# A middle table summed between the small picks, with a ring of four PSUM banks for the picks

**Profiler page.** How to read it: one execution, slowest core, us unless ns; L and a number is a source line. 1 busy time by engine, 2 the same in 40 slices (tenths; PEclk the granted TensorE clock), 3 DMA queues, 4 the chain that set the end, 5 groups by cost and what they waited for, 6 DMA issues and landing times.

```text
span 183.6 us, 3228 instructions
## 1 busy us (share of the span) xinstructions
PE 151.2 (82%) x1200; PEld 92.8 (51%) x1200; DVE 132.3 (72%) x373; ACT 75.0 (41%) x139; POOL 96.6 (53%) x106
## 2 busy tenths in 40 slices
PE   0189699996398998997974699979996999869992
PEld 0026124874385453534453365865575757654581
DVE  2699995379777999979999376488756688164433
ACT  2169998586132575555320224322432123111400
POOL 2620747810005878778778777777777777400000
PEclk9999755899659999999999699999999999988999
DMA  4999999999999479951131111111111111100000
GB/s 160 412 407 423 422 399 385 402 375 305 313 258 214 88 237 374 347 197 29 24 88 29 21 30 32 21 29 21 32 29 23 29 31 22 21 0 0 0 0 2
DMA packets 6878, 28.60 MB, mean 156 GB/s; under 512 B 2192, under 2 KB 2800, under 8 KB 5200
## 3 DMA queue, kind: packets, MB, share of 16 engines
q1 hardware_dynamic: 3024, 21.58, 30.0%
q0 software_dynamic: 3616, 6.36, 16.7%
q10 hardware_dynamic: 224, 0.47, 0.8%
HBM read 28.40 MB, written 0.01 MB: 155 GB/s over the span
## 4 chain that ended last, share of the span: by engine, by line
PE 41%; POOL 25%; issue 11%; DVE 10%; ACT 6%; DMA 5%; POOLq 1%; SPq 0%; DVEq 0%; ACTq 0%
PE psH L854 14%; PE psH L867 8%; POOL feat_rows L358 8%; POOL slots L358 7%; POOL prods L358 7%; PE psD L780 7%; PE psL L803 6%; ACT area L426 3%; DMA q_sb<-in_qconst 3%; POOL rows L358 2%; PE psD L784 2%; DMA prods<-in_big,ids_sb 2%; PE psZ L831 2%; DVE prods L558 1%; PE psL L817 1%
## 5 line engine op out<-in xcount | busy, mean ns | idle before, releaser
L854 PE MATMUL psH<-mask_z,w_sb 128*128 128x512 f32 x128 | 61.3, 609 | 0.0
L358 POOL DMA_INDIRECT rows<-in_big,ids_sb x32 | 31.5, 984 | 41.4 <-PE psL L803 19.1
L854 PEld LDWEIGHTS psH<-mask_z,w_sb 128*128 128x128 f32 x128 | 24.4, 197 | 22.9 <-issue 18.9
L358 POOL DMA_INDIRECT slots<-in_big,ids_sb x32 | 30.7, 958 | 9.7 <-issue 9.4
L867 PE MATMUL psH<-w_sb,lot 128*128 128x256 f32 x128 | 30.3, 389 | 0.0
L867 PEld LDWEIGHTS psH<-w_sb,lot 128*128 128x128 f32 x128 | 24.2, 194 | 3.6 <-issue 0.5
L485 ACT ACTIVATE lot<-lot 128x512 f32<-128x512 f32 (+1 forms) x20 | 10.5, 544 | 31.7 <-DVE lot L686 31.7
L780 PE MATMUL psD<-featAT,hotc_sb 96*128 96x512 bf16 x44 | 19.4, 546 | 3.3 <-ACT mask_z L426 1.5
L453 ACT ACTIVATE mask_z<-psZ 128x512 f32<-128x512 f32 x16 | 9.5, 594 | 29.9 <-PE psZ L831 25.4
L686 DVE TENSOR_TENSOR lot<-psH,lot 128x512 f32<-128x512 f32 (+1 forms) x20 | 11.3, 583 | 14.1 <-PE psH L854 14.1
L575 DVE TENSOR_REDUCE msums<-slots 128x49 f32<-128x3136 f32 x6 | 20.4, 3413 | 0.0
(11 more groups left out here) (66 smaller groups left out, 235.1 us busy)
## 6 DMA issues: line engine op xcount, KB each, us to landing
slots<-in_mid SPq DMA_DIRECT2D x8, 1568.0 KB, 23.8
lot<-in_small SPq DMA_DIRECT2D x4, 1568.0 KB, 13.5
slots<-in_mid POOLq DMA_DIRECT2D x2, 1568.0 KB, 23.5
w_sb<-in_w SPq DMA_DIRECT2D x1, 1024.0 KB
rows<-in_big,ids_sb POOLq DMA_INDIRECT x32, 6.0
w_sb<-in_w SPq DMA_DIRECT2D x1, 512.0 KB
slots<-in_big,ids_sb POOLq DMA_INDIRECT x32, 2.5
hotc_sb<-in_hotc ACTq DMA_DIRECT2D x1, 384.0 KB, 4.8
```

Of the source, the lines that this page charges most:

```text
L358: pool.indirect_dma_start(out=rows[:, f, t, :] if f < NFIRST else rows_last[t // GT][:, f - NFIRST, t % GT, :], out_offset=None, in_=big[f ...
L854: last = t_.matmul(psH[:, n % 2, :], w1_sb[:, k0 + c, m * P:(m + 1) * P], zT[:, u % 2, c, :], start=(c == 0), stop=(c == KE - 1))
```

**Old kernel.**

| what | value |
|---|---|
| time, median of 3 runs | 184.71 us (184.33 to 187.68) |
| profiled execution: its own time, its span | 185.43 us, 183.6 us |
| PE busy | 151.2 us (82%) |
| DVE (VectorE) busy | 132.3 us (72%) |
| POOL (GpSimd) busy | 96.6 us (53%) |
| ACT (ScalarE) busy | 75.0 us (41%) |
| mean granted PE clock | 0.926 |
| HBM read | 28.40 MB |

**Task.**

```python
e = jnp.stack([tbl_f[ids[:, f]] for f in range(32)], axis=1)   # 2048 x 32 x 64
s = jnp.sum(e, axis=-1)
z = s[:, ROW] * s[:, COL]                                      # 496 pairs, i < j
h = jnp.concatenate([z, dense_ctx], axis=1)                    # 512 columns
h = jnp.maximum(h @ W_top1 + b_top1, 0.0)                      # 512 x 512
h = jnp.maximum(h @ W_top2 + b_top2, 0.0)                      # 512 x 256
y = h @ W_top3
```

**Patch.** The two halves of middle table 2 are summed earlier, one between the takes of groups 2 and 3 and one after the first take of group 3; the splitting in parts is a function of its own (`mid_parts`). The small picks use four PSUM banks in turn, two of them those of layer 1, whose first two pieces therefore wait for the last small take. The loads of table 2 are issued ahead of those of the two weight matrices, and the slots of the last two middle tables are changed. The amount of work is the same.

```diff
--- before.py
+++ after.py
@@ -34,7 +34,7 @@
 
 ADDED = (0, 1)
 NSLOT = 5
-SLOTS_OF = ((0,), (1,), (2, 3), (4, 0), (1, 2))
+SLOTS_OF = ((0,), (1,), (2, 3), (4, 2), (3, 0))
 SMALL = sorted((f for f in range(FIELDS) if ROWS[f] < 2000), key=lambda f: -ROWS[f])
 MIDDLE = [f for f in range(FIELDS) if 2000 <= ROWS[f] < 20000]
 LARGE = [f for f in range(FIELDS) if ROWS[f] >= 20000]
@@ -123,15 +123,18 @@
 SMALL_HOTS = GROUPS * NI
 SMALL_PICKS = TILES
 AHEAD = 36
+PICK_RING = 4
 
 
 
 MID_PICKS = GROUPS * NMID
 
 
-def pieces(k):
-
-    return sum(len(SLOTS_OF[i]) for i in range(k))
+
+
+SUMMED_AFTER = (3, 4, 2, 6, 8)
+SPLIT_AFTER = (2, 3, 1, 4, 5)
+PIECES = sum(len(x) for x in SLOTS_OF)
 
 
 def hots_beside(g, m):
@@ -268,6 +271,10 @@
         psL = ps("psL", [P, 2, 512])
         psZ = ps("psZ", [P, 1, 512])
         psH = ps("psH", [P, 2, 512])
+
+        def pick_bank(n):
+
+            return (psL[:, 0, :], psL[:, 1, :], psH[:, 0, :], psH[:, 1, :])[n % PICK_RING]
 
         d_ids = sem("d_ids")
         d_q = sem("d_q")
@@ -321,9 +328,6 @@
                 sp.dma_start(slots[:, SLOTS_OF[k][0], :], mids[k][:, 0, :]).then_inc(d_mid[k][0], 16)
             sp.dma_start(dense_sb[:, :, :], dense).then_inc(d_dense, 16)
             sp.dma_start(b1_sb[:, :], b1).then_inc(d_vec, 16)
-            sp.dma_start(w1_sb[:, :, :], w1).then_inc(d_w1, 16)
-            sp.dma_start(w2_sb[:, :, :], w2).then_inc(d_w2, 16)
-
             def mid_half(k, i):
                 sp.dma_start(slots[:, SLOTS_OF[k][i], :], mids[k][:, i, :]).then_inc(d_mid[k][i], 16)
 
@@ -336,7 +340,10 @@
                     sp.wait_ge(mid_summed, n - NSLOT + 1)
                 if k not in ADDED:
                     mid_half(k, i)
-            sp.wait_ge(mid_summed, pieces(NMID))
+                if n == 3:
+                    sp.dma_start(w1_sb[:, :, :], w1).then_inc(d_w1, 16)
+                    sp.dma_start(w2_sb[:, :, :], w2).then_inc(d_w2, 16)
+            sp.wait_ge(mid_summed, PIECES)
             sp.dma_start(b2_sb, b2).then_inc(d_last, 16)
             sp.dma_start(w3_sb, w3).then_inc(d_last, 16)
             sp.wait_ge(y_made, TILES)
@@ -396,7 +403,7 @@
                     pool.wait_ge(zE_ready, 2)
                 if g == 2:
 
-                    pool.wait_ge(mid_summed, pieces(NMID))
+                    pool.wait_ge(mid_summed, PIECES)
                     step = l1_done(GROUPS - 1) + 1
                 for f in range(NFIRST, NBIG):
                     pool.wait_ge(h_done, step if g >= 2 else min(step, l1_done(GROUPS - 1)))
@@ -549,13 +556,15 @@
                 link(v.tensor_tensor(wrest[:, :], wide[:, :], parts[0], ALU.subtract))
                 v.tensor_tensor(wlast[:, :], wrest[:, :], parts[1], ALU.subtract).then_inc(parts_ready, 1)
 
-            def small_take(g):
+            def small_take(g, between=None):
 
                 dve.wait_ge(hot_done, NI * (g + 1))
                 for t in range(GT):
                     n = g * GT + t
+                    if between and t == 1:
+                        between()
                     dve.wait_ge(picked, n + 1)
-                    v.tensor_tensor(prod[:, t, :], psL[:, n % 2, 0:SCOLS], masks[:, g % 2, t, :],
+                    v.tensor_tensor(prod[:, t, :], pick_bank(n)[:, 0:SCOLS], masks[:, g % 2, t, :],
                                     ALU.mult).then_inc(taken, 1)
                 dve.wait_ge(taken, GT * (g + 1))
                 tt = slice(g * GT, (g + 1) * GT)
@@ -574,9 +583,9 @@
                     dve.wait_ge(d_mid[k][i], 16)
                     v.reduce_sum(msums[:, k, i * QM // 2:(i + 1) * QM // 2], r.rearrange("p (r d) -> p r d", d=D),
                                  axis=AX.X).then_inc(mid_summed, 1)
-                if i + 1 < len(SLOTS_OF[k]):
-                    return
-                dve.wait_ge(mid_summed, pieces(k + 1))
+
+            def mid_parts(k):
+                dve.wait_ge(mid_summed, SUMMED_AFTER[k])
                 link(v.tensor_tensor(mrest[:, k, :], msums[:, k, :], mparts[k][0], ALU.subtract))
                 v.tensor_tensor(mlast[:, k, :], mrest[:, k, :], mparts[k][1], ALU.subtract).then_inc(mparts_ready, 1)
 
@@ -720,19 +729,24 @@
             big_rows(1, 0, 2)
             early_big(first)
             small_take(2)
-            small_take(3)
+            mid_sum(2, 0)
+            small_take(3, lambda: mid_sum(2, 1))
+
+            mid_parts(2)
             early_small(second)
             mid_sum(0, 0)
+            mid_parts(0)
             mid_sum(1, 0)
-            mid_sum(2, 0)
+            mid_parts(1)
             early_group(2)
-            mid_sum(2, 1)
             mid_sum(3, 0)
             early_group(3)
             mid_sum(3, 1)
+            mid_parts(3)
             for k in range(4, NMID):
                 for i in (0, 1):
                     mid_sum(k, i)
+                mid_parts(k)
             for j in range(NMID):
                 mid_take(j)
             late_z(0)
@@ -795,12 +809,12 @@
                 if t == 0:
                     pe.wait_ge(hot_done, NI * g + PACKS)
                 n = g * GT + t
-                if n >= 2:
-                    pe.wait_ge(taken, n - 1)
+                if n >= PICK_RING:
+                    pe.wait_ge(taken, n - PICK_RING + 1)
                 for k in range(PACKS):
                     c0, c1 = pack_span(k)
                     for i in range(3):
-                        last = t_.matmul(psL[:, n % 2, c0:c1], hots[g][:, k, t * P:(t + 1) * P],
+                        last = t_.matmul(pick_bank(n)[:, c0:c1], hots[g][:, k, t * P:(t + 1) * P],
                                          parts[i][:, c0:c1], start=(i == 0), stop=(i == 2))
                 last.then_inc(picked, 1)
 
@@ -809,7 +823,7 @@
                 g, k = divmod(j, NMID)
                 pe.wait_ge(hot_done, SMALL_HOTS + j + 1)
                 if g == 0:
-                    pe.wait_ge(mparts_ready, k + 1)
+                    pe.wait_ge(mparts_ready, SPLIT_AFTER[k])
                 n = SMALL_PICKS + j
                 pe.wait_ge(taken, n - 1)
                 for t in range(GT):
@@ -835,6 +849,8 @@
 
                 r = n - 2
                 if r < 0:
+
+                    pe.wait_ge(taken, SMALL_PICKS)
                     return
                 if r < MT1 * GROUPS:
                     pe.wait_ge(part_copied, r + 1)
```

**After the run.**

| kernel | median us | its profiled span |
|---|---|---|
| before | 184.7 | 183.6 |
| changed | 189.9 (188.91 to 190.65) | 188.2 |

What follows compares the result with a forecast made beforehand. GpSimd's gather string, gated by layer 1 pieces, was taken to set the time: 3.4 us of gather shift plus 2 us of clock less 0.6 us of uncertain overlap, +4.8 us, gave 189.5 us, range 186.5 to 191.8.

Steps and rivals of the forecast that it cites:

- The gather string sets the end, and a delay of it reaches it.: GpSimd issues 80 gathers back to back, one per 1.25 us, until 157 us; any lasting delay reaches the end.
- uncertain overlap: Some 0.6 us taken off the sum of the gather shift (3.4 us) and the clock (2 us).
- The gate had 0.38 us of slack and binds now.: Group 2's second-field gathers wait for the second layer 1 piece: 62.20 to 62.58 us; less this slack, gathers shift 3.4 us.
- Last take 3.8 us later.: VectorE before layer 1: 6.8 us of sums less 3.0 us of idle removed; last take ends at 60.9 us.
- The clock adds about 2 us, since TensorE idles from 52 to 61 us.: First 4 to 5 us of transposes and layer 1 at half speed after TensorE's idle: an estimated 2 us.
- Picking ends near 52.2 us with four banks and GpSimd starts 4 us sooner.: TensorE's picking ends near 52.2 instead of 56.5 us; GpSimd starts about 4 us sooner, but only with four gathers.
- The part of the ring.: Four banks for the small picks: picks 10 and 11 no longer wait for VectorE, picking ends near 52.2 us.
- The gain of the sums taken out of the later stretch is not on the path.: VectorE's later work shortens, but group 0's gathers land only as it gets to them; no size given.
- The end follows 26 us after the last gather.: After GpSimd's last gather, at 157 us in the kernel before, the end comes 26 us later.

**Why the predicted time was right, and which steps were not.**

The forecast was 189.5 us, measured were 189.9 us (184.7 before). The main cause of the slowdown: the two 3.4 us sums ahead of the last small take, and the half clock that falls on layer 1's start, hold back the second layer 1 piece by 5.3 us (62.20 to 67.50 us), and GpSimd's string of gathers, which sets the end, waits for that piece. Without the string's waits for layer 1 pieces (in the fields of groups 2 and 3 that come first, and in the later fields of group 0), with all else as changed, the kernel took 182.53 us, 7.4 us less. Moving one of the two sums behind the last take gave 186.81 us, 3.1 us less.

- *The gather string sets the end, and a delay of it reaches it.* Right. Fifth gather +5.20 us, last gather +4.64 us, span +4.6 us. The forecast took 0.6 us off as "uncertain overlap", without a mechanism. The real 0.56 us has another source: the kernel before had some longer gathers in between that the changed one had not. That the two agree is luck.
- *The gate had 0.38 us of slack and binds now.* It binds: an idle of 6.58 us in front of the fifth gather, which the forecast implies ("the next still need two layer 1 pieces") without giving its length. The slack was mis-sized: even where the gather waits for the piece, 0.28 us pass between the two (67.50 to 67.78 us), so only 0.10 us was free. The shift of the gathers adds up as 3.73 + 1.56 - 0.10 us, to 5.20 us but for rounding; the forecast had 3.8 + 2 - 0.38.
- *Last take 3.8 us later.* Right: 3.73 us.
- *The clock adds about 2 us, since TensorE idles from 52 to 61 us.* Right in kind, a little large: 1.56 us (transposes 0.46, first piece 1.10). The idle time came in two parts, 2.39 us inside the last pick and 4.57 us until 61.54 us. With TensorE kept busy in the second part, transposes and piece ran at full clock, the fifth gather went 1.45 us sooner, and the kernel took 187.75 us. How much of the 2.1 us in the time is due to that is not shown: the last gather went only 0.63 us sooner, and the rest lies behind it.
- *Picking ends near 52.2 us with four banks and GpSimd starts 4 us sooner.* Wrong. Picking ended at about 56.0 us and GpSimd started 0.46 us sooner: TensorE stopped for 2.39 us in the middle of the last pick, waiting for no engine. The trace shows a packet of program code arriving just before it went on (see the last part). It cost the forecast nothing, as the gate came later anyway.
- *The part of the ring.* The forecast saw in it only a help. With ring and new loads alone, sums as before, the kernel took 187.12 us, 2.5 us more than before (interval 0.6 to 3.8 us): with no wait for VectorE between picks, the pause comes into the open, and the half clock behind it falls on layer 1 in place of the picks. Of 2.97 us at the fifth gather some 2.5 us are half clock. With the sums in and only two banks it took 192.19 us, 2.3 us more than the changed kernel. So "the sums cost it all" would be false: in this order, ring and loads cost 2.5 us and the sums 2.7 us more.
- *The gain of the sums taken out of the later stretch is not on the path.* Right while the gate holds: with the gates away, the changed kernel is 0.9% faster than the one before. Whether the kernel before would gain from that too was not tried, and ring and loads were not run apart, so whose the 2.5 us are is shown for both together; the pause and the clock in the trace point to the ring, and the weights had arrived before TensorE came to need them.
- *The end follows 26 us after the last gather.* Right for both kernels (26.3 and 26.2 us), but it is not fixed. In three of the eight profiled kernels it took 24.5 to 24.7 us: the clock stayed at 1.00 there, behind the same 2.5 us of idle time of TensorE. Why is not known, so a difference of 1.6 us between two kernels can come from there.

**What to carry to other kernels.**

An idle gap of one engine is free only if nothing that another engine's gate counts stands behind it: before filling VectorE's gaps with later work, follow what is released by the last instruction behind the filling, up to the string that sets the end. A wait put in to pace a DMA string deserves a run of its own with the wait removed: with it the changed kernel is 2.9% slower than the kernel before, without it 0.9% faster. And when a part is undone for a test, look at what the undoing puts in front of other consumers: with both sums directly behind the last take the kernel took 189.13 us, which read alone would have cleared the sums, though a new wait further on had taken the place of the old one. A number alone also doesn't tell where the time went: follow the difference from gate to last gather to end before you call it the share of a cause.

**What the runs showed of the hardware.**

TensorE stopped with nothing released at the same matmuls of the code in all six kernels in which it was not held up there by VectorE: 21 matmuls into pick 11 (0.69 us in the changed kernel, 1.05 us with ring and loads alone, 2.53 us at most) and 15 into pick 15 (2.39 and 3.21 us, 1.97 us at least). Between the two lie 12 + 2 + 66 + 48 = 128 matmuls (the chain of the run with ring and loads alone, whose groups are x12, x2, x66 and x48), 256 instructions with their weight loads.

The DMA packets show what arrives there. One queue is of kind `instruction` and moves packets of 16 KB (9 of them, 0.15 MB, in the changed kernel's span), one of them ahead of the end of each pause (share of 16 engines in a stretch of 0.1 us; the changed kernel from 53.00 us, ring and loads alone from 53.90 us):

```profile
q8 instruction: 1, 0.02, 55.4%
q8 instruction: 1, 0.02, 54.9%
```

TensorE goes on at 55.38 and 56.40 us, 2.3 and 2.4 us after the starts of these packets. All twelve pauses of the six kernels end 2.2 to 2.5 us after the start of such a packet, though they are 0.69 to 3.21 us long. In the kernel before, the packet starts between 53.5 and 53.6 us, and TensorE makes its step at that place at 55.87 us. So the pauses are waits for the next block of program code; this is read from the twelve times, no run moved a block. Why the block is not asked for earlier stays open. It is not slow on its way: in the changed kernel the packet at 53 us took 0.89 us (55.4% of 16 times 0.1 us), with the bulk loads running, and the one at 134 us 0.92 us, with 28 GB/s in all (130 to 140 us). What goes on before a packet starts the trace does not show. No run took the loads away.

The Trainium skill, page "Runtime: NRT & Kernel Launch", section "Instruction fetch mechanics", says that code is fetched in blocks of 256 instructions over a DMA queue and that this is mostly hidden. The spacing and the packets of 16 KB agree; hidden it is not here.

A pause moved by a few microseconds also moves the stretch at half clock: a pick of 33 matmuls took 0.98 us at 0.50 (before) and 0.82 us at 1.00 (66 in 1.64 us with ring and loads alone), while the first f32 layer 1 piece took 1.81 us at 1.00, 2.91 us partly and 3.41 us wholly at 0.50.
